# First attention and linear as one pipeline of frames, with GpSimd making all of linear's rows

## What was changed

The block `linear` is gone. Its work for group s stands in the frames of the first attention 16 frames later: z by GpSimd alone, the transposes into the bank that the attention's transposes use, one bank for the products, the sum into x by VectorE at lag 27. The attention's v product gets one bank instead of two. The rstd chain runs over both layers' statistics at once (32 columns instead of 16). At the start the first group has a chain of its own, interleaved with the preparation of weights; adj blocks 0 and 1 are loaded among the first x groups, 2 and 3 behind the small vectors; W1 is loaded in frame 28 instead of at the start. The experts' W2 is loaded in the second attention, in four parts. Its memory holds linear's z and zT until then.

```diff
@@ Weights.sync
         load_group(sp, m, a, 1, 1)
+        load_adj(sp, m, a, 0, 0, adj_in)
         load_group(sp, m, a, 2, 2)
+        load_adj(sp, m, a, 1, 1, adj_in)
         load_group(sp, m, a, 3, 3)
...
+        load_adj(sp, m, a, 2, 2, adj_in)
+        load_adj(sp, m, a, 3, 3, adj_in)
@@ layer0, sync
-            sp.dma_start(m.w1x[:, :, :], a["L1_ffn_W1"].rearrange("e d f -> d e f")).then_inc(w1_in, 16)
-            run_frames(sp, step, 12, 4)
+            for t in range(NG + 12):
+                if t == NG - UN:
+                    sp.dma_start(m.w1x[:, :, :], a["L1_ffn_W1"].rearrange("e d f -> d e f")).then_inc(w1_in, 16)
+                step(Frames(t // UN, t % UN, NG, False))
@@ layer0, gpsimd
+                if f.live(16):
+                    s, q = f.group(16), f.slot(16, 2)
+                    pool.wait_ge(rstd_done, (s // UN + UN + 2) * Rstd.STEPS)
+                    if f.past(16, 2):
+                        pool.wait_ge(t2_done, s - 1)
+                    make_z(pool, m, s, z2[q], rows_of(m.run_rstd, s, 1), rows_of(m.run_shift, s, 1), z2_pool_ready)
@@ layer0, tensor
                     if f.past(0, 1):
                         pe.wait_ge(zT_copied, s)
+                    if f.past(16, 0):
+                        pe.wait_ge(zT2_copied, s - 15)
                     transpose_graphs(pe, bk[:, T_B, :], m.z[:, q, :], m.ident, t_done)
...
-                    if f.past(1, 2):
-                        pe.wait_ge(v_copied, s - 1)
+                    if f.past(1, 1):
+                        pe.wait_ge(v_copied, s)
...
+                if f.live(15):
+                    s, q = f.group(15), f.slot(15, 2)
+                    pe.wait_ge(z2_pool_ready, s + 1)
+                    pe.wait_ge(zT_copied, count(s + 16))
+                    if f.past(15, 1):
+                        pe.wait_ge(zT2_copied, s)
+                    transpose_graphs(pe, bk[:, T_B, :], z2[q], m.ident, t2_done)
...
+                if f.live(16):
+                    s, q = f.group(16), f.slot(16, 2)
+                    pe.wait_ge(zT2_copied, s + 1)
+                    if f.past(16, 1):
+                        pe.wait_ge(x2_done, s)
+                    for j in range(GRP):
+                        c = slice(j * D, (j + 1) * D)
+                        i = pe.matmul(bk[:, Y_B, c], zT2[q][:, c], m.wf[:, :], start=True, stop=True)
+                    i.then_inc(y_done, 1)
@@ layer0, scalar
+                if f.live(15):
+                    s, q = f.group(15), f.slot(15, 2)
+                    act.wait_ge(t2_done, s + 1)
...
+                    act.copy(zT2[q], bk[:, T_B, :]).then_inc(zT2_copied, 1)
@@ layer0, vector
+                if f.live(16):
+                    s = f.group(16)
+                    v.wait_ge(x_done, s + 1)
+                    statistics_of(v, m, s, 1, 0, stats2_done)
+                    statistics_of(v, m, s, 1, 2, stats2_done)
+                if f.live(LAST):
+                    s = f.group(LAST)
+                    v.wait_ge(y_done, s + 1)
+                    v.tensor_tensor(grp(m.X, s), grp(m.X, s), bk[:, Y_B, :], ALU.add).then_inc(x2_done, 1)
@@ layer1, sync
+                    if not f.body and f.it == 1:
+                        sp.dma_start(m.w2x[:, 2 * k:2 * k + 2, :, :],
+                                     a["L1_ffn_W2"][2 * k:2 * k + 2, :, :].rearrange("e (c p) d -> p e c d", p=P))\
+                          .then_inc(m.w2_in, 16)
```

More of the change, by code:

```diff
@@ L150, in load_group, with load_adj @@
                  a["x"][bass.ds(s * GRP, GRP), :, :].rearrange("g n d -> n g d")).then_inc(m.x_in[k], 16)
+def load_adj(sp, m, a, s, k, adj_in):
+    sp.dma_start(by_graph(m.adj_in[:, k, :]),
+                 a["adj"][bass.ds(s * GRP, GRP), :, :].rearrange("g n d -> n g d")).then_inc(adj_in[k], 16)
 class Weights:
@@ L171, in bank, with sync @@
         return self.m.banks[:, i, first:first + n]
-    def sync(self, sp):
+    def sync(self, sp, adj_in):
         m, a, raw, vecs = self.m, self.a, self.m.raw, self.vecs
@@ L206, in tensor @@
         pe.matmul(self.bank(2, 0, 2 * D), m.centre, m.w12_in, start=True, stop=True).then_inc(self.product, 1)
-        pe.wait_ge(self.copied, 1)
+        pe.wait_ge(self.copied, 2)
         pe.matmul(self.bank(3, 0, D), self.a12T, self.wcT, start=True, stop=True).then_inc(self.product, 1)
-        pe.wait_ge(self.copied, 2)
+        pe.wait_ge(self.copied, 5)
         pe.matmul(self.bank(4, 0, D), self.wcT, self.b_s, start=True, stop=False)
         pe.matmul(self.bank(4, 0, D), self.a1b, self.wcT, start=False, stop=True).then_inc(self.product, 1)
-        pe.wait_ge(self.copied, 3)
+        pe.wait_ge(self.copied, 6)
     def tensor_rest(self, pe, part):
@@ L222, in tensor_rest @@
         else:
-            pe.wait_ge(self.copied, 4)
+            pe.wait_ge(self.copied, 7)
             pe.matmul(self.bank(7, 0, D), m.centre, self.wfT, start=True, stop=False)
@@ L235, in settle, with vector @@
         v.wait_ge(self.m.small, self.n)
-    def vector(self, v, first_rows):
-        m, mark = self.m, self.mark
+    def vector(self, v, first_rows, chain):
+        m, mark, copied = self.m, self.mark, self.copied
         mark(v.memset(self.zero, 0.0))
@@ L242, in vector @@
         mark(v.memset(m.nought[:, :], 0.0))
-        first_rows()
+        first_rows(0, 1)
         self.settle(v)
+        chain(0, 1)
         v.wait_ge(self.first_in, 16 * 5)
-        for to, j in ((self.a1b, 0), (self.a2b, 1)):
-            mark(v.tensor_scalar(to, self.zero, self.vecs[:, j:j + 1], 1.0 / D, ALU.add, ALU.mult))
+        mark(v.tensor_scalar(self.a1b, self.zero, self.vecs[:, 0:1], 1.0 / D, ALU.add, ALU.mult))
+        chain(2)
+        mark(v.tensor_scalar(self.a2b, self.zero, self.vecs[:, 1:2], 1.0 / D, ALU.add, ALU.mult))
+        chain(3)
         v.wait_ge(self.product, 1)
-        mark(v.tensor_copy(self.wcT, self.bank(0, 0, D)))
-        mark(v.tensor_copy(self.a12T, self.bank(0, D, D)))
+        v.tensor_copy(self.wcT, self.bank(0, 0, D)).then_inc(copied, 1)
+        chain(4)
+        v.tensor_copy(self.a12T, self.bank(0, D, D)).then_inc(copied, 1)
+        chain(5, 6)
         self.settle(v)
-        v.sem_inc(self.copied, 1)
         v.wait_ge(self.product, 2)
-        mark(v.tensor_scalar(m.w12[:, 0:D], self.bank(2, 0, D), 1.0 / D, None, ALU.add))
-        mark(v.tensor_copy(m.w12[:, D:], self.bank(2, D, D)))
+        v.tensor_scalar(m.w12[:, 0:D], self.bank(2, 0, D), 1.0 / D, None, ALU.add).then_inc(copied, 1)
+        chain(7)
+        v.tensor_copy(m.w12[:, D:], self.bank(2, D, D)).then_inc(copied, 1)
+        chain(8)
         v.wait_ge(self.product, 3)
-        mark(v.tensor_tensor(self.b_s, self.bank(3, 0, D), self.a2b, ALU.add))
-        self.settle(v)
-        v.sem_inc(self.copied, 1)
+        v.tensor_tensor(self.b_s, self.bank(3, 0, D), self.a2b, ALU.add).then_inc(copied, 1)
+        chain(9, 10, 11, 12, 13)
+        first_rows(1, 2)
         v.wait_ge(self.product, 4)
-        mark(v.tensor_scalar(m.m_w[:, :], self.bank(4, 0, D), -1.0, None, ALU.mult))
-        self.settle(v)
-        v.sem_inc(self.copied, 1)
+        v.tensor_scalar(m.m_w[:, :], self.bank(4, 0, D), -1.0, None, ALU.mult).then_inc(copied, 1)
+        first_rows(2, 4)
     def vector_rest(self, v, part):
@@ L325, with rows_of, statistics_of, count @@
 CHAIN = (0, 1, 2, 3), (4, 5, 6, 7), (8, 9, 10), (11, 12, 13)
[L328 to L360, removed]
+RUNS = 3
+LAST = 27
+def rows_of(t, s, half):
+    return t[:, (s // UN + half * UN) % RUNS, half * UN * GRP + (s % UN) * GRP:half * UN * GRP + (s % UN + 1) * GRP]
+def statistics_of(v, m, s, half, j, done):
+    run, col = (s // UN + half * UN) % 2, half * UN * GRP + (s % UN) * GRP + j
+    v.bn_stats(m.run_stats[:, run, col:col + 2, :].rearrange("p a b -> p (a b)"),
+               m.X[:, s * W + j * D:s * W + (j + 2) * D].rearrange("p (g d) -> p d g", g=2)).then_inc(done, 1)
+def count(n):
+    return max(0, min(NG, n))
 def layer0(nc, m, a):
@@ L383, in layer0 @@
         e_done, elu_done, x_done = sem("e_done"), sem("elu_done"), sem("x_done")
-        w1_in, b1_in, w2_in = sem("w1_in"), sem("b1_in"), sem("w2_in")
+        w1_in, b1_in = sem("w1_in"), sem("b1_in")
+        stats2_done = sem("stats2_done")
+        z2_act_ready, z2_pool_ready = sem("z2_act_ready"), sem("z2_pool_ready")
+        t2_done, zT2_copied = sem("t2_done"), sem("zT2_copied")
+        y_done, x2_done = sem("y_done"), sem("x2_done")
         w1_done, w1_copied = sem("w1_done"), sem("w1_copied")
@@ L388, in layer0 @@
         rstd = Rstd(nc, m.four, rstd_done)
-        linear_rstd = Rstd(nc, m.four, m.f_rstd_done)
+        layer1_rstd = Rstd(nc, m.both, m.b_rstd_done)
         bk = m.banks
-        T_B, PT_B, U_B, S_B, V_B, H_B = 0, 1, 2, 3, 4, 6
+        T_B, PT_B, U_B, S_B, V_B, Y_B, H_B = 0, 1, 2, 3, 4, 5, 6
+        z2, zT2 = m.z_lin, m.zT_lin
         p_norm = m.h_s
@@ L401, in step @@
                     load_group(sp, m, a, s, k)
-                if f.live(8):
```

(216 more changed lines are left out.)

8 lines of the change are left out of this document (4 added, 4 removed).

## The computation

```python
x = x + attention0(layernorm(x), adj)      # the change: first attention
x = x + layernorm(x) @ weight.T + bias     # the change: linear
x = x + attention1(layernorm(x), adj)
x = x + experts(layernorm_free(x))         # 2 of 8 experts for each graph, W1, W2, then a layer norm

def attention0(f, adj):                    # f: (128, 128, 128)
    h = f @ W
    logits = (h @ a_1).T + h @ a_2 + (h @ a_12) @ h.T
    e = where(adj > 0, leaky_relu(logits, 0.2), -9e15)
    return elu(f @ W_1 + (softmax(e) @ f) @ W_2)
```

## Where the time went without the edit

| | us |
|---|---|
| time, median of 3 runs (lowest to highest) | 748.14 (747.52 to 751.63) |
| the profiled execution's own time, its span | 748.86, 747.0 |
| TensorE matmul busy in the span | 670.5 (90%) |
| VectorE busy | 613.1 (82%) |
| ScalarE busy | 460.3 (62%) |
| GpSimd busy | 358.2 (48%) |

### Profiler output for the unedited kernel

The page is one execution under the profiler, slowest core; times in us unless marked ns, Lnnn a source line. Parts: engine busy times, 40 slices in busy tenths (PEclk is TensorE's granted clock), DMA queues, the critical chain, the costliest instruction groups (busy, mean ns, idle before and its releaser), DMA issues. The chain is left out here.

```text
span 747.0 us, 20510 instructions
## 1 busy us (share of the span) xinstructions
PE 670.5 (90%) x5305; PEld 622.1 (83%) x5306; DVE 613.1 (82%) x2487; ACT 460.3 (62%) x1287; POOL 358.2 (48%) x644
## 2 busy tenths in 40 slices
PE   4699999999978879999999984999999999999990
PEld 2588989999868768899898973999999988888890
DVE  5868888988589988988888684357989898888898
ACT  1277878787568738878787841346565655555553
POOL 2376767676444534434334001335546465444452
PEclk9799999999999999999999985899999999999996
DMA  7934343220300001221122110233444433334423
GB/s 204 253 113 137 113 136 114 65 72 22 115 1 0 0 31 49 86 78 72 70 78 84 64 71 9 95 123 92 142 141 139 137 119 117 127 122 121 118 85 99
DMA packets 91076, 71.19 MB, mean 95 GB/s; under 512 B 6524, under 2 KB 82054, under 8 KB 91014
## 3 DMA queue, kind: packets, MB, share of 16 engines
q1 hardware_dynamic: 89856, 69.96, 29.9%
q10 hardware_dynamic: 1158, 0.53, 0.3%
HBM read 28.98 MB, written 8.45 MB: 50 GB/s over the span
## 5 line engine op out<-in xcount | busy, mean ns | idle before, releaser
L310 POOL TENSOR_SCALAR sb_z<-sb_X,sb_rstd_both,sb_shift_both 128x128 f32<-128x128 f32 x256 | 123.0, 494 | 125.2 <-PE banks L303 44.0
L1245 PE MATMUL banks<-sb_zT,sb_MASK 128*128 128x128 f32 x1024 | 138.3, 279 | 10.4 <-DVE sb_MASK L1337 10.0
L1319 ACT ACTIVATE sb_uT<-banks 128x512 f32<-128x512 f32 x128 | 76.4, 597 | 102.8 <-PE banks L1245 102.7
L1258 PE MATMUL banks<-sb_w2x,sb_uT 128*128 x1024 | 137.6, 278 | 0.3 <-issue 0.2
L1245 PEld LDWEIGHTS banks<-sb_zT,sb_MASK 128*128 128x128 f32 x1024 | 126.2, 194 | 13.3 <-issue 12.3
L1258 PEld LDWEIGHTS banks<-sb_w2x,sb_uT 128*128 128x128 f32 x1024 | 125.4, 193 | 2.1 <-issue 1.2
L1220 POOL TENSOR_TENSOR sb_xv<-sb_z,sb_e_s 128x512 f32<-128x512 f32 x32 | 41.4, 1294 | 135.9 <-issue 106.8
L318 ACT ACTIVATE sb_p_s<-sb_l_s,sb_nmax 128x128 f32<-128x128 f32 x256 | 100.4, 410 | 9.6 <-DVE sb_l_s L593 6.2
L445 POOL TENSOR_SCALAR sb_h_s<-sb_p_s,sb_rden,sb_nought 128x128 f32<-128x128 f32 x128 | 68.8, 551 | 51.8 <-DVE sb_rden L610 44.7
L310 POOL TENSOR_SCALAR sb_z<-sb_X,sb_rstd,sb_shift 128x128 f32<-128x128 f32 x128 | 57.3, 459 | 22.8 <-DVE sb_shift L143 22.8
L1381 DVE SCALAR_TENSOR_TENSOR sb_t_s<-banks,sb_weight,sb_xv 128x128 f32<-128x128 f32 x128 | 44.0, 345 | 29.4 <-PE banks L1258 28.7
(11 more groups left out here) (210 smaller groups left out, 1598.9 us busy)
## 6 DMA issues: line engine op xcount, KB each, us to landing
sb_MASK<-sb_w1x SPq DMA_DIRECT2D x124, 128.0 KB, 2.0
sb_X<-in_x SPq DMA_DIRECT2D x32, 256.0 KB, 3.2
sb_adj_in<-in_adj SPq DMA_DIRECT2D x32, 256.0 KB, 3.4
sb_x_copy<-sb_X SPq DMA_DIRECT2D x32, 256.0 KB, 2.3
sb_e_s<-d_b SPq DMA_DIRECT2D x32, 256.0 KB, 3.3
out_x<-sb_adj_in SPq DMA_DIRECT2D x32, 256.0 KB, 2.3
sb_MASK<-sb_mask SPq DMA_DIRECT2D x32, 128.0 KB, 3.1
sb_mask<-sb_MASK SPq DMA_DIRECT2D x32, 128.0 KB, 2.0
```

The costliest lines, as they stand in the source:

```text
L310: i = pool.tensor_scalar(z[:, j * D:(j + 1) * D], m.X[:, bass.ds(s * W + j * D, D)], rstd[:, j:j + 1], shift[:, j:j + 1], ALU.mult, ALU.add)
L1245: i = pe.matmul(bk[:, H_B + j % 2, n * P:(n + 1) * P], m.w1_top[:, q, TOPK * j + n // CH, (n % CH) * P:(n % CH + 1) * P], m.zT[:, q, j * D ...
L1258: i = pe.matmul(bk[:, Y_B + j, n * D:(n + 1) * D], m.g_s[:, j % 2, (n * CH + c) * P:(n * CH + c + 1) * P], w2[:, bass.ds(e[n] + c * D, D)] ...
L1319: act.activation(m.g_s[:, j % 2, :], bk[:, H_B + j % 2, :], ACT.Gelu).then_inc(g_ready, 1)
```

## Expected

TensorE was taken to bound the double frames, narrowly ahead of VectorE. The next attention would start at 248 us instead of 268, a gain of 20, less 2 for waits between engines: 748 - 18 = 730 us, between 720 and 742.

## Timing with the edit

New time over old: 1.0973, so slower.

The kernel after takes 818.81 us (median of 4 runs, 813.37 to 827.96) against 749.88 of the kernel before (median of 4): 1.0973 times as long, 95% interval 1.0874 to 1.1071. It is slower by some 70 us where a gain of 18 was forecast. The profiled execution took 827.96 us, with a span of 825.0. All ratios in this document compare fast runs alone, those not far above the fastest of their kernel, so they are not the quotients of the medians beside them, and the profiled execution of the kernel after is its slowest run.

A forecast was written before the change was run, and what follows sets the result against it.

The forecast's parts named there:

- TensorE sets the pace of the double frames: Frames with attention and linear together: TensorE leads narrowly at about 6.6 us each, VectorE needing 6.0 and GpSimd 5.5.
- The strongest way to the other side: Double frames take 8 us instead of 6.6, adding 22 us, about 752 us; slower by over 0.5% given 0.06.
- The head: Start of the kernel: loading two adj blocks among the first x, and W1 later, brings first scores some 5 us earlier.
- The tail: Behind the last scores: 34 us of GpSimd for linear's rows and normalisations, 4 us for last transpose, product and add.
- W2's later load costs nothing: Loading W2 later falls into a stage with free DMA and costs nothing.
- The forecast had 248 for this start: Start of the attention after linear: claimed at 248 us instead of 268, a gain of 20 us.
- 210: Time of the last scores: 194 - 5 + 21 = 210 us.
- the sum had 21: Linear adds 12 products, 1.3 us, to TensorE in each of 16 double frames, 21 us in all.

## Review

### Why the prediction was wrong

730 us was forecast, between 720 and 742, and 818.81 us was measured, against 749.88 before the change. The main cause: the change closed a loop between TensorE and VectorE that spans one frame. It acts in the double frames, those in which the attention of one group and linear of an earlier group stand together. TensorE's product for linear in frame t needs its one bank back, that is VectorE's add of the group before. That add stood at lag 27 (VectorE adds for group s in its frame s + 27), at the end of the VectorE frame which begins with the scores that TensorE makes earlier in the same frame t. TensorE's list behind the product holds the next scores. So neither engine can run ahead: at full clock 5.1 us, nearly all VectorE's, and 4.7 us of TensorE follow one another, 9.87 us. With the add one frame earlier (lag 26, one number changed) a double frame fell from 11.4 to 6.90 us and the time from 818.81 to 738.89 us; with the add moved to the beginning of its frame at lag 27, to 6.87 us and 741.09 us.

Point by point:

- **That TensorE sets the pace of the double frames, 6.6 us each.** This step failed. It compared the work of each engine in a frame and took the largest, which holds only if no engine's frame waits for another's frame that waits for it. In the kernel after, TensorE was busy 124 of 173 us there and VectorE 78, and a frame took 11.4 us; over 15 frames that is 72 us more than forecast. Once the loop was cut, the sum itself was nearly right: 6.9 us against 6.6, with TensorE busy 103 of 104 us.
- **The strongest way to the other side: single banks and in-order engines wait in turn, frames of 8 us, 752 us.** The right kind of mechanism, named; for any slowdown over 0.5% the forecast gave 0.06. Its size was not worked out. The diff would have given it: follow the wait of linear's product to the add (lag 27), the add to the scores at the head of its frame (lag 11), the scores to TensorE's frame (lag 1), and see that one frame's difference is left; then the two parts add up, not the larger of them counts.
- **The clock was left out.** In the double frames the granted clock was 0.87 (1.00 in single frames). With useless products put into TensorE's gap it was 1.00, a frame took 10.15 us, loop and all, and the kernel 803.56 us. Of the 4.5 us that a frame lost (11.4 less 6.9), some 3.0 are the loop at full clock (9.87 less 6.90) and the rest, 1.5, goes with the lower clock.
- **The head: first scores 5 us earlier.** Right for the first scores: 23.3 us instead of 29.2. At the scores of group 10 only 2.5 us of it were left (79.5 us instead of 82.0); with lag 26 it was 4.7 us.
- **The tail: 34 us of GpSimd and 4 more behind the last scores.** Too small even without the loop: with lag 26 the next block started 49 us behind the last scores, and 61 us in the kernel after. The sum took GpSimd alone. In the last frames of attention the adds came 5.3 to 6.2 us apart with lag 26; VectorE's remaining attention and the preparation of W1 stand between them there. Then most came 2.0 us apart, where linear's product and VectorE's add took turns on the one bank, each waiting for the other, while GpSimd needed 1.74 us for a group. So the single bank by itself was not what cost 80 us, but it does show in the tail.
- **W2's later load costs nothing.** Nothing speaks against it: from the start of the second attention on, 476.7 us against 478.9. A cost of a few us would not show, as another trace with the early load (v's bank halved, the rest as before the change) took 468.2 us for the same stretch.

The idea is thus worth little even without the loop: 738.89 us is a ratio of 0.9906 (0.9849 to 0.9963) to the kernel before, whose own runs beside it spread from 737.21 to 754.31 us. Little of that 1% can be put down to the pipeline. With lag 26 the second attention started at 266.1 us, with the add moved to the beginning of its frame at 269.6, and before the change at 268.1; what else differs in the traces lies behind that, where the kernel before and the one with v's bank halved run the same code and still took 478.9 and 468.2 us. The forecast had 248 for this start. Of the 18 us between 248 and 266.1, 7 had been lost by the last scores (217 instead of 210) and 11 in the tail (49 instead of 38). The 7 fit the frames: 15 double frames took 23.7 us more than as many single ones, and the two in which linear comes in 4.2 us more, 28 us in all where the sum had 21. Two lesser suspects: v's bank halved in the kernel before made no difference that can be told (747.87 us, ratio 0.9974, interval 0.9881 to 1.0066), and linear's rows made by GpSimd alone did not lead in the double frames, where it was busy 82 of 104 us with lag 26. What the tail would take with a second bank for linear's product, or with rows shared between GpSimd and ScalarE, was not tried.

### What to carry to other kernels

When stages are laid into one pipeline, follow every wait that gives a buffer back, through the in-order lists, to the frame it ends in, and count frames around the circle: with one frame left, the latencies of both engines add up, and the largest work per frame is only a lower bound. A return of a buffer belongs ahead of the engine's wait for the newest data, or a frame earlier; here one number was worth 80 us. In the profile this loop showed as two engines that each waited for the other once a frame (95.2 and 48.7 us in 173 us), with none of them full.

### What the runs showed of the hardware

TensorE's clock fell in the double frames of the kernel after: 0.87 granted over 115 to 288 us, where it did its products in bursts with a wait of 2.6 to 3.9 us for the add in every frame. The granted clock moved between two levels, 1.00 and 0.50 of full speed (2.4 and 1.2 GHz). Apart from the last, a double frame took from 9.87 us, all at the upper level, up to 13.4 us. Nearly the same wait came out either way. Behind a wait of 2.95 us that ended at 248.81 the product took 1.13 us; behind the next, of 2.94 us, it took 2.05 us, and the granted clock, 0.99 from 256 to 258 us while TensorE waited, was 0.50 from 258 to 260:

```profile
248.81 1.13 PE L526 MATMUL banks<-sb_wf,sb_w2x 128*128 128x128 f32 x8 [2.95 <-DVE sb_X L690]
...
258.67 2.05 PE L526 MATMUL banks<-sb_wf,sb_w2x 128*128 128x128 f32 x8 [2.94 <-DVE sb_X L690]
...
256.00:258.00 2.00, 0.00 (x0) 0.00 (x0) 1.97 (x5) 0.00 (x0) 1.96 (x4) 0.99 0.20 66
258.00:260.00 2.00, 1.33 (x6) 1.36 (x7) 0.53 (x1) 0.00 (x0) 2.00 (x5) 0.50 0.00 0
```

Longer stretches differ in the same way: 190 to 210 us ran at 1.00, and the next 10 us at 0.68.

```profile
190.00:200.00 10.00, 7.00 (x57) 6.36 (x56) 5.08 (x25) 4.93 (x15) 5.69 (x12) 1.00 0.14 41
200.00:210.00 10.00, 7.00 (x57) 6.36 (x57) 4.90 (x19) 4.93 (x15) 5.69 (x12) 1.00 0.13 40
210.00:220.00 10.00, 6.77 (x33) 5.57 (x32) 4.48 (x17) 2.54 (x5) 5.69 (x12) 0.68 0.14 41
```

The Trainium skill describes such a thing on the page "TensorE: Matmul & The Clock Gate", section "HAM oscillation — how this bites in real kernels": in a matmul loop that waits for loads in every turn, the clock is taken back in the wait, and every turn starts at the lower level. This case agrees in part, with a wait for VectorE in place of the wait for loads: the clock was 0.87 with the gap and 1.00 with products in it, but only some turns were hit.
